# A tokenizer and a Mamba stage on one core: eighteen unread TensorE products taken out

## The diff under test

The helper `keep_busy` and its three calls are taken out. Nothing is put in their place.

```diff
-            def keep_busy(n, bank=None):
-
-                bank = ring["banks"][ring["at"] % len(ring["banks"])] if bank is None else bank
-                pe.wait_ge(*reader[bank])
-                w_in = weight(WMAM, W_MAM, "W_in")
-                for _ in range(n):
-                    pe.matmul(BANK[bank], w_in[:, 0, 0:P], w_in[:, 0, 0:512], start=True, stop=True)
...
                             tokens(h[0])[:, :, :, 0:WIN], CT)
-                keep_busy(1)
                 pe.wait_ge(S["gagg"], 1)
...
                 rotate(range(len(ACC), len(ACC) + 4))
-                keep_busy(2)
                 pe.wait_ge(S["u_silu"], DIT)
...
                     product(o[:, 0:N], w["W_in"], m * P, (m + 1) * P, h[0], CT).then_inc(*fills(("win", m)))
-                keep_busy(6, len(ACC))
                 pe.wait_ge(S["cb_ready"], 3)
```

## The computation

```python
# end of the tokenizer
gq = (_ln(cls, ga_ln_q_g, ga_ln_q_b) @ ga_wq).reshape(b, H8, DH)
gkv = _ln(local_out, ga_ln_kv_g, ga_ln_kv_b) @ ga_wkv
...
gattn = jax.nn.softmax(jnp.einsum('bhd,bhnd->bhn', gq * scale, gk), axis=-1)
gagg = jnp.einsum('bhn,bhnd->bhd', gattn, gv).reshape(b, 1, C)
cls_out = cls + gagg @ ga_proj_w + ga_proj_b
patch_out = local_out @ mod_w + mod_b
return jnp.concatenate([patch_out, cls_out], axis=1)
...
# Mamba
u, res = jnp.split(x @ W_in, 2, axis=-1)
...
u = up[:, :L] * W_conv[:, 0] + up[:, 1:L + 1] * W_conv[:, 1] + up[:, 2:L + 2] * W_conv[:, 2]
u = jax.nn.silu(u)
x_dbl = u @ W_x
dt, Bm, Cm = jnp.split(x_dbl, [DT_RANK, DT_RANK + D_STATE], axis=-1)
delta = jax.nn.softplus(dt @ W_dt + b_dt)
...
h = dA * h + dbu
y = jnp.einsum('bdn,bn->bd', h, c)
...
y = y + u * D_param
y = y * jax.nn.silu(res)
return y @ W_out
```

## Where the time went without the edit

| What | Value |
|---|---|
| time, median of 3 runs (lowest to highest) | 600.71 us (598.76 to 601.65) |
| the profiled execution: its time, its span | 597.8 us, 595.8 us |
| mean granted TensorE clock over the span | 0.952 |
| TensorE matmuls (PE): busy, share of the span | 505.1 us, 85% |
| VectorE (DVE): busy, share | 385.5 us, 65% |
| ScalarE (ACT): busy, share | 257.7 us, 43% |
| the chain that ended last: PE, DVE | 64%, 22% |
| the 18 unread matmul records: one of them (median) | 592 ns |

### Its profile

One profiled execution on the slowest core, in us unless ns is written; L12 is line 12 of the kernel. 1 busy time (PEld: TensorE's weight loads), 2 busy tenths in 40 slices (PEclk: granted clock), 3 DMA queues, 4 the chain that ended last, 5 costly groups with the idle time before them and its releaser, 6 DMA issues.

```text
span 595.8 us, 7484 instructions
## 1 busy us (share of the span) xinstructions
PE 505.1 (85%) x2834; PEld 392.7 (66%) x2834; DVE 385.5 (65%) x682; ACT 257.7 (43%) x455; POOL 138.1 (23%) x96
## 2 busy tenths in 40 slices
PE   2999998889878795899999054999986999999996
PEld 1566543765435453899998043887763787899995
DVE  1366779455877965677657967477548565765563
ACT  2352422137998541355633310153355544644431
POOL 0271000001595691077721001800000041000000
PEclk9999999899999998799999585999999999999999
DMA  9840000025000009800003000000097000000000
GB/s 291 284 171 0 2 1 0 1 99 219 1 0 1 1 12 417 360 2 1 2 1 142 0 0 1 1 2 1 1 378 338 1 2 0 1 1 1 1 1 22
DMA packets 5682, 41.08 MB, mean 69 GB/s; under 512 B 596, under 2 KB 1632, under 8 KB 4240
## 3 DMA queue, kind: packets, MB, share of 16 engines
q1 hardware_dynamic: 5648, 40.61, 17.5%
HBM read 40.28 MB, written 0.33 MB: 68 GB/s over the span
## 4 chain that ended last, share of the span: by engine, by line
PE 64%; DVE 22%; ACT 4%; issue 3%; POOL 3%; DMA 2%; SPq 1%; POOLq 0%; DVEq 0%; ACTq 0%
PE bank L526 20%; PE bank L555 8%; PE bank L557 8%; PE bank L556 8%; PE bank L817 5%; DVE SCR L1342 2%; DMA PAT<-in_patches 2%; PE bank L644 2%; PE bank L583 1%; PE bank L630 1%; DVE BIG L1342 1%; DVE PAT L1634 1%; PE bank L631 1%; PE bank L632 1%; DVE SCR L1620 1%
## 5 line engine op out<-in xcount | busy, mean ns | idle before, releaser
L2648 POOL TENSOR_TENSOR BIG_R<-BIG,WTOK_R 128x768 fp32r<-128x768 f32 x24 | 46.6, 1960 | 42.3 <-ACT WTOK_R L2247 42.3
L526 PE MATMUL bank<-H,PAT 128*128 128x160 f32 (+1 forms) x288 | 43.8, 313 | 2.2 <-issue 0.9
L526 PEld LDWEIGHTS bank<-H,PAT 128*128 128x128 f32 (+1 forms) x288 | 41.5, 197 | 4.9 <-issue 2.6
L555 PE MATMUL bank<-PAT_R,BIG_R 128*128 128x320 f32 x128 | 39.6, 309 | 0.0
L2147 ACT ACTIVATE SQ<-ZX 128x320 f32<-128x320 f32 x14 | 6.6, 469 | 60.3 <-DVE ZX L1380 60.0
L555 PE MATMUL bank<-WTOK_R,BIG_R 128*128 128x320 f32 x96 | 31.7, 330 | 0.4 <-DVE SCR L1692 0.4
L1620 DVE TENSOR_TENSOR SCR<-SCR,bank 128x1280 f32<-128x1280 f32 x18 | 26.0, 1484 | 8.0 <-PE bank L800 7.9
L526 PE MATMUL bank<-WTOK,BIG 128*128 128x512 f32 x72 | 31.1, 592 | 0.0
L556 PE MATMUL bank<-WTOK_R 128*128 128x320 f32 x96 | 30.7, 320 | 0.0
L557 PE MATMUL bank<-WTOK_R 128*128 128x320 f32 x96 | 30.6, 319 | 0.0
L2299 ACT ACTIVATE SCR<-PAT 128x640 f32<-128x640 f32 x36 | 26.8, 826 | 8.2 <-PE bank L817 8.2
(11 more groups left out here) (422 smaller groups left out, 1379.4 us busy)
## 6 DMA issues: line engine op xcount, KB each, us to landing
BIG<-in_w_exp SPq DMA_DIRECT2D x2, 4608.0 KB, 13.4
BIG<-in_w_fh SPq DMA_DIRECT2D x2, 4096.0 KB, 23.2
PAT<-in_patches SPq DMA_DIRECT2D x16, 256.0 KB
PAT<-in_w_l SPq DMA_DIRECT2D x1, 4096.0 KB, 15.9
WTOK<-in_w_tok SPq DMA_DIRECT2D x1, 2304.0 KB, 15.1
PAT<-in_w_l SPq DMA_DIRECT2D x1, 2192.0 KB, 7.8
WMAM<-in_w_mam SPq DMA_DIRECT2D x1, 2048.0 KB, 18.2
WTOK<-in_w_f SPq DMA_DIRECT2D x1, 2048.0 KB, 7.8
```

The lines of the kernel that those rows point to most:

```text
L526: ins = pe.matmul(out, w[:, k, m0:m1], x[:, k] if xs is None else xs(k), start=(k == 0), stop=(k == tiles - 1))
L555: pe.matmul(out, wl, x, start=(first and k == 0), stop=False)
L2648: pool.tensor_tensor(BIG_R[:, c], BIG[:, c], exact(exp_hi[e % 2][:, at:at + PART]), ALU.subtract).then_inc(*did("w_lo"))
```

## On the chip

New time over old: 1.0057, so slower.

The kernel after takes 603.26 us (median of 6 runs, 603.0 to 605.17), the kernel before beside it 600.07 us (6 runs, 598.34 to 601.65): a ratio of 1.0057 with a 95% interval of 1.0035 to 1.0078. That is 3.2 us slower, for less work. The profiled execution after took 605.17 us, the slowest of the six; the one before took 597.8 us, less than any of its six. The two traces differ by 7.3 us of span (603.1 and 595.8 us), more than the medians do, and why is part of what follows.

What follows compares the result with a forecast made beforehand. A chain of dependent steps across TensorE, ScalarE and VectorE, with TensorE waiting in between, was taken to bound the kernel. No gain from the removal and clock losses of 1.3 and 2.5 us made 3.8 us: 604.5 us, range 601.2 to 607.8.

Steps and rivals of the forecast that it cites:

- The main cause: Where the change acts: TensorE stands idle longer, and such pauses elsewhere go with a lower clock, each fall costing 1.7 us.
- No gain from the removal: The 18 removed records end before TensorE is next wanted, off the chain that ends last, so removing them gains nothing.
- The first product: Ahead of the class token's projection: the removed work there fits into a wait; no cost was given for removing it.
- The pauses: TensorE idle without a product for about 3.4 us before `u @ W_x` and about 5.6 us before the loop.
- The first fall: At `u @ W_x`, 2.34 us of products from 134.93, with what follows: half clock there costs 1.3 us.
- The second fall: At the loop's start, 2.15 us of matmuls at 155.38 and another like it behind: low clock costs 2.5 us.
- a later fall that drops out: At 176 us, inside the loop: this fall may drop out and give 1.7 us back; not counted in the 3.8 us.
- The sum: Costs of 1.3 us at `u @ W_x` and 2.5 us at the loop's start give 3.8 us.
- The way to no change: Falls lie in pauses or are hidden by VectorE and ScalarE, or one at 176 drops out: 601.2 us; within 0.5%: 0.33.

## Review

### Why the prediction was right, and where its sizes were off

The prediction was 604.5 us, in a range of 601.2 to 607.8, slower because TensorE would idle and lose its clock; measured were 603.26 us against 600.07. Each kernel was traced twice.

- **The main cause.** It said that the removal gains nothing and that the longer pauses would halve TensorE's clock. The main cause of the 3.2 us is just this loss of clock: with the removed products put back at 2 columns in place of 512, so that every instruction and wait stands but TensorE does next to no work, the kernel took 603.55 us, as with the products gone, and 12 runs had a median granted clock of 0.9305, against 0.946 in 35 runs of the kernel before.
- **No gain from the removal.** It said that the products ended before TensorE was wanted. That holds in the traces of before, where the twelve records of the last call end about 0.5 us ahead of the loop.
- **The first product, missed.** It said that the single product "also fits into a wait" and gave its removal no price. This step failed: in the four traces in which that product is out or has 2 columns the clock fell 1.6 to 2.4 us behind the start of the class token's projection (read from slices of 0.25 us), and in the four with it the clock was still 1.00 there. In the first trace of the kernel after this is at 129.0 us, about 5 us ahead of the products of `u @ W_x`. The fall slows the products of the class token, and with them the SiLU of `u`: from the start of these products to that of `u @ W_x` it took 5.77 us in the second trace of after and 5.76 us with 2 columns, for 5.34 before, but 5.34 in the first trace of after too. So the price seen is 0 to 0.4 us. With the single product alone taken out the kernel took 600.39 us, a ratio of 1.001 (0.9986 to 1.0035), so by the times a price of its own is not shown.
- **The pauses.** It put TensorE's pauses at about 3.4 us ahead of `u @ W_x` and 5.6 us ahead of the loop. In the kernel after they were 2.13 and 3.23 us in one trace and 2.09 and 3.94 us in the other, since the work ahead of them already ran in part at half speed. With only the two products ahead of `u @ W_x` out the first pause was 3.22 us, and with only the six ahead of the loop out the second was 3.95 us.
- **The first fall was priced too low.** It took 1.3 us for the products of `u @ W_x` and what follows, on the ground that part of the low stretch lies in waits. This term failed in size. These eight products alone went from 2.34 to 4.46 us, the same in both traces of after, and from the class token's projection to the loop's start the two traces of the kernel after are 4.91 and 2.53 us longer than before. In the first of them the clock stayed at 0.50 for 20.5 us, so that the products of `dt @ W_dt` and of the B and C columns joined the chain.
- **The second fall was priced well, but what came back was left out of the sum.** It took 2.5 us for the loop's start, and put a later fall that drops out at nothing in the sum, naming it only as a way not to end slower. With the six products ahead of the loop alone taken out, the part of the loop up to VectorE's first product of `diagonal`, a step some 14 us into the loop, took 17.10 us for 14.41, that is 2.69 us more; in the two traces of after it was 2.39 and 3.06 us more. The next part, up to VectorE's first product of `finish`, where the kernel before has a fall at 176 us, took 1.41 us less with the six out, and 0.64 and 1.42 us less after. Of the loop as a whole 1.27 us are left with the six out, and that kernel took 601.13 us, 1.4 us above the median before. The loop took 69.44 and 69.33 us in the two traces of after, and 67.70 and 69.93 us in those of before, so that in a single execution this net cost is lost among falls that come anyway.
- **The sum.** It was 3.8 us and the medians give 3.2 us (2.1 to 4.7 by the interval of the ratio). One term was too low, and the time that comes back was missing; the two errors have opposite signs, and that they cancel in part is luck.
- **The way to no change.** As the strongest way not to end slower it named that the falls lie in the pauses or are hidden, or that the later fall at 176 us drops out and gives 1.7 us back. Both happened in part. That fall is gone in three of the four traces in which the six products are out or have 2 columns, and in these three the part of the loop that held it took 25.45 to 25.49 us for 26.87, about 1.4 us less. A fall around 141 us cost nothing with only the six products out, since VectorE had the chain. But the falls at `u @ W_x` and at the loop's start have no such cover.

What stays open: how the 3.2 us divide among the three places, and what share lies outside them. Each place was taken out alone, with 0.7 to 1.4 us by the medians and 0.6 to 2.3 us by the ratios, but the intervals are as wide as that, and a product that was kept could itself run at half speed into the chain.

### What to carry to other kernels

Work whose result nobody reads can carry time: before it is taken out, look at what its engine would do in its place, and at the granted clock behind other pauses of the same length in the same trace. Price a fall of the clock by the matmuls on the chain that it meets at half speed, and not by its length: here, from the kernel before to the kernel after, 15.4 us more at half clock went with 3.6 us more of time. Then look for a later fall that may drop out: here up to 1.4 us came back behind a start of the loop that had cost 2.4 to 3.1 us. Where the moment of a fall differs from one execution to the next, one pair of traces shows the mechanism but not the size; that needs the medians of many runs.

### What the runs showed of the hardware that was not expected

- The same kernel gives different falls from one execution to the next. In 35 runs the kernel before took 596.03 to 602.45 us, with granted clocks from 0.954 in the fastest to 0.940 in the slowest. In its two traces the loop took 67.70 us at a clock of 0.97 and 69.93 us at 0.93. The Trainium skill, in "TensorE: Matmul & The Clock Gate", section "What's actually happening", calls the slow start of a kernel run-variable, as it depends on the monitor's phase at the start. The traces show falls in the middle of a kernel that vary likewise; that such a phase is the reason, no run here shows.
- A fall does not need an engine that stands still: in the kernel after, TensorE was busy for 2.14 of the 4.0 us ahead of the fall at 129.0 us.
- Products that were put in to hold the clock can cost time when they meet a low clock themselves: with the single one out and the two behind it kept, these two ran at half speed, 3.70 us for 1.90, and held up the products of `u @ W_x` behind them, so that the loop started 1.68 us later behind the class token's projection.
